# Ternary down tiles first, one wait fewer per column block, and another order in the last down product

**Profile.** One profiled execution on the slowest core, in us unless ns is written; L12 is line 12 of the kernel. 1 busy time (PEld: TensorE's weight loads), 2 busy tenths in 40 slices (PEclk: granted clock), 3 DMA queues, 4 the chain that ended last, 5 costly groups with the idle time before them and its releaser, 6 DMA issues.

```text
span 2038.1 us, 40475 instructions; the slowest of 8 cores (2017.0 to 2038.1 us)
## 1 busy us (share of the span) xinstructions
PE 1896.5 (93%) x14882; PEld 1025.8 (50%) x14882; DVE 1217.5 (60%) x1836; ACT 944.8 (46%) x1261; POOL 367.6 (18%) x444
## 2 busy tenths in 40 slices
PE   3699999899998787999999999999999999999997
PEld 3477777677776433444444444444444444444443
DVE  0265665777876648876556556556556556555553
ACT  1366667576765532335334434434434444344340
POOL 2011111122221127401111102102112112111110
PEclk9899999999998888999999999999999999999999
DMA  9989797577767624263562662652753653644636
GB/s 145 246 220 259 228 263 227 156 207 226 224 204 209 201 77 124 47 155 92 146 145 88 161 141 77 175 124 84 159 137 93 161 125 103 155 115 123 145 81 178
DMA packets 263264, 317.37 MB, mean 156 GB/s; under 512 B 176928, under 2 KB 205728, under 8 KB 258976
## 3 DMA queue, kind: packets, MB, share of 16 engines
q1 hardware_dynamic: 215328, 197.34, 36.9%
q0 software_dynamic: 47744, 117.45, 22.6%
HBM read 251.82 MB, written 37.75 MB: 142 GB/s over the span
## 4 chain that ended last, share of the span: by engine, by line
PE 85%; DMA 6%; DVE 4%; issue 3%; another core or an unknown queue 1%; ACT 1%; POOL 0%; SPq 0%; DVEq 0%; POOLq 0%; ACTq 0%
PE pb L779 24%; PE pb L842 16%; PE pb L600 10%; PE pS L779 7%; PE pb L613 5%; PE pb L714 4%; PE pb L724 3%; PE pD L842 3%; PE pS L842 3%; PE pD L779 2%; DMA wk_sb<-wk 2%; PE pb L647 1%; DMA w_hbm<-p0w 1%; DMA s1x<-s_hbm 1%
## 5 line engine op out<-in xcount | busy, mean ns | idle before, releaser
L842 PE MATMUL pb<-ring,hqT 128*128 128x512 fp8e4 x1536 | 418.6, 379 | 4.1 <-DVE ht L1061 4.1
L842 PEld LDWEIGHTS pb<-ring,hqT 128*128 128x128 f16 x1536 | 149.8, 98 | 189.3 <-issue 10.6
L779 PE MATMUL pb<-wgs,xA 128*128 128x512 fp8e4 x896 | 229.7, 378 | 7.6 <-DVE ht L1061 0.9
L536 POOL TENSOR_TENSOR ht<-ht,hq 128x512 f32<-128x512 f32 x112 | 141.6, 1265 | 499.9 <-ACT hq L1382 499.9
L1403 ACT ACTIVATE ht<-ht,cons,qm 128x1024 f32<-128x1024 f32 x128 | 148.5, 1231 | 96.0 <-DVE qm L1116 89.6
L1061 DVE TENSOR_TENSOR ht<-pb,ht 128x512 f32<-128x512 f32 x128 | 88.5, 692 | 154.9 <-ACT ht L1363 101.0
L779 PE MATMUL pb<-wus,xS 128*128 128x512 fp8e4 x672 | 172.5, 379 | 0.0
L600 PE MATMUL pb<-xTb,wq_sb 128*128 128x128 bf16 x2048 | 131.7, 230 | 43.6 <-DMA wq_sb<-wq 25.7
L1363 ACT ACTIVATE ht<-pb,cons,xsc 128x512 f32<-128x512 f32 x128 | 99.5, 777 | 150.9 <-PE pb L779 102.7
L1124 DVE TENSOR_SCALAR hq<-ht 128x1024 f16<-128x1024 f32 x128 | 95.0, 748 | 107.7 <-DMA hqT<-hq 77.4
L1096 DVE TENSOR_REDUCE amp<-ht 128x1 f32<-128x1024 f32 x128 | 154.9, 1210 | 1.8
(11 more groups left out here) (145 smaller groups left out, 3037.4 us busy)
## 6 DMA issues: line engine op xcount, KB each, us to landing
ring<-w_hbm SPq DMA_DIRECT2D x128, 512.0 KB, 4.7
x_c<-x SPq DMA_DIRECT2D x32, 512.0 KB, 6.9
s_hbm<-x_c SPq DMA_DIRECT2D x32, 512.0 KB, 6.0
p0in<-wg POOLq DMA_DIRECT2D x32, 512.0 KB, 6.9
p0in<-wu POOLq DMA_DIRECT2D x32, 512.0 KB, 6.4
p0in<-wd POOLq DMA_DIRECT2D x32, 512.0 KB, 5.2
s1x<-s_hbm SPq DMA_DIRECT2D x32, 512.0 KB, 3.6
r2t<-s_hbm SPq DMA_DIRECT2D x32, 512.0 KB, 5.1
```

The lines of the kernel that those rows point to most:

```text
L536: eng.tensor_tensor(hsl, hsl, gsc[p % 2], ALU.mult).then_inc(p_m1, 1)
L779: mm = eng.matmul(bank[:], xo[:, x0 + ic * 128:x0 + (ic + 1) * 128], wsb[:, w0 + ic * step:w0 + ic * step + 512], start=first and ic == 0, ...
L842: mm = eng.matmul(bk[r][:], hqT[k][:, kt * 128:(kt + 1) * 128], ring[l % 4][:, wo_:wo_ + 512], start=(kt == 0), stop=(kt == 31))
```

**Timings so far.**

- time, median of 3 runs: 2034.79 us (2031.06 to 2038.64)
- profiled execution, its own time: 2039.7 us
- its span, slowest core: 2038.1 us (cores 2017.0 to 2038.1)
- TensorE busy: 1896.5 us (93%)
- VectorE, ScalarE, GpSimd busy: 1217.5, 944.8, 367.6 us
- 0 to 60 us: TensorE busy, DMA: 23.36 us, 148 GB/s
- 60 to 120 us: 45.44 us, 246 GB/s
- 120 to 300 us: 176.18 us, 247 GB/s
- 440 to 760 us: 280.83 us, 192 GB/s, mean granted clock 0.94
- 760 to 820 us: 44.07 us, mean granted clock 0.89
- 1060 to 1500 us: 434.70 us, mean granted clock 1.00

**Task.**

```python
# x: (8, 4096, 1024); 16 heads of 64; INNER = 4096
def hla(x):                       # linear attention of second order, causal, a scan over t
    q, k, v = x @ W_q, x @ W_k, x @ W_v
    # per head and step:
    #   G += k (k . C_QV);  S_K += k k^T;  C_QV += q v^T;  o = q . (S_K C_QV - G)
    return o @ W_o

def weight_quant(w):              # ternary: -1, 0, 1 times the mean magnitude of the whole matrix
    s = 1 / clip(mean(abs(w)), 1e-5);  return clip(round(w * s), -1, 1) / s
def act_quant(x):                 # 8 bits per row
    s = 127 / clip(max(abs(x), -1), 1e-5);  return clip(round(x * s), -128, 127) / s
def bitlinear(x, w): return act_quant(x) @ weight_quant(w).T

x = layernorm(x + hla(x))
h = silu(bitlinear(x, w_gate)) * bitlinear(x, w_up)
y = layernorm(x + bitlinear(h, w_down))
```

**Change tried.** It reorders the ternary units so that the down tiles come first, gives them four output buffers (two for VectorE, two for ScalarE; two small tensors share their space with others), and moves their stores from SyncE's queue to GpSimd's, ahead of the load that takes the freed input buffer. The weight sums start one chunk later. GpSimd makes the differences `wT3` at other points. In stage two `p1` no longer waits for `v_m0`, `down` takes that wait (and `v_m1`) only before the second chunk's product, pair 1's blocks run the second chunk one block behind, and the last down product has an order of its own: first half of the contraction for all four banks, then bank by bank, with the vector work following each bank. Some roundings and scalings change place.

```diff
--- before.py
+++ after.py
@@ -42,9 +42,10 @@
 
 def unit_of(u):
 
-    if u < 64:
-        return u // 8 % 2, u % 8, u // 16
-    return 2, u - 64, 0
+    if u < 32:
+        return 2, u, 0
+    v = u - 32
+    return v // 8 % 2, v % 8, v // 16
 
 
 def sum_block(W3, k):
@@ -57,7 +58,7 @@
 
 def sums_at(i):
 
-    lo, hi = (min(max(k, 0), 14) * 48 // 14 for k in (i, i + 1))
+    lo, hi = (min(max(k - 1, 0), 13) * 48 // 13 for k in (i, i + 1))
     return range(lo, hi)
 
 
@@ -156,7 +157,7 @@
         d_wq, d_wk, d_wv, d_wo = sems("d_wq", 2), sems("d_wk", 2), sems("d_wv", 2), sems("d_wo", 2)
         d_xT = sems("d_xT", 2)
         d_x, d_s1 = sems("d_x", 3), sems("d_s1", 3)
-        d_p0, d_w8 = sems("d_p0_", NP0), sems("d_w8_", 2)
+        d_p0, d_w8 = sems("d_p0_", NP0), sems("d_w8_", 4)
         d_ps = sems("d_ps", NPS)
         d_s1l, d_xop = sem("d_s1l"), sems("d_xop", 2)
         d_ring, d_r2, d_y = sems("d_ring", 4), sems("d_r2_", 2), sems("d_y", 2)
@@ -222,8 +223,7 @@
         wo_sb = E1(nc.sbuf_tensor("wo_sb", [128, 8 * D], BF16))
         p0in = [E1(nc.sbuf_tensor(f"p0in{i}", [128, D], F32)) for i in range(NP0)]
         p0lo = E1(nc.sbuf_tensor("p0lo", [128, D], BF16))
-        p0w8 = [E1(nc.sbuf_tensor(f"p0w8_{i}", [128, D], FP8)) for i in range(2)]
-        p0acc = E1(nc.sbuf_tensor("p0acc", [128, 48], F32))
+        p0w8 = [E1(nc.sbuf_tensor(f"p0w8_{i}", [128, D], FP8)) for i in range(4)]
         p0sum = E1(nc.sbuf_tensor("p0sum", [128, 3], F32))
         x_c = [E1(nc.sbuf_tensor(f"x_c{i}", [C, D], F32)) for i in range(3)]
         xTb = [E1(nc.sbuf_tensor(f"xTb{i}", [128, 2 * D], BF16)) for i in range(2)]
@@ -243,7 +243,6 @@
         rstd = E1(nc.sbuf_tensor("rstd", [C, 2], F32))
         trium = E1(nc.sbuf_tensor("trium_sb", [C, 4 * C], BF16))
         ident = E1(nc.sbuf_tensor("ident_sb", [C, C], BF16))
-        ones = E1(nc.sbuf_tensor("ones", [128, 128], F32))
         p01.close()
 
         p2 = st.enter_context(ExitStack())
@@ -269,6 +268,8 @@
         gsc = [hq[i].ap().bitcast(F32) for i in range(2)]
 
 
+        p0acc = p0w8[3].ap().bitcast(F32)[:, 0:48]
+        ones = p0lo.ap().bitcast(F32)[:, 0:128]
         psum_in = [t.ap().bitcast(F32)[:, k * 2048:(k + 1) * 2048]
                    for t in (wgs, wus) for k in range(4)][:NPS]
         NSQ = sum(on_act(u) for u in range(96))
@@ -282,11 +283,19 @@
             return ((s_w8 if on_act(u) else v_w8),
                     sum(on_act(u) == on_act(m) for m in range(u + 1)))
 
+        def w8_buf(u):
+
+            return (2 if on_act(u) else 0) + (unit_done(u)[1] - 1) % 2
+
+        def w8_uses(u):
+
+            return (unit_done(u)[1] + 1) // 2
+
         def w8_out(u):
 
             wi, b, ss = unit_of(u)
             if wi == 2:
-                return p0w8[u % 2][:]
+                return p0w8[w8_buf(u)][:]
             return (wgs, wus)[wi][:, (ss * 8 + b) * D:(ss * 8 + b + 1) * D]
 
 
@@ -298,10 +307,11 @@
             e.wait_ge(v_w8, 96 - NSQ)
             for i in range(3):
                 e.wait_ge(d_s1[i], 16 * ((32 - i + 2) // 3))
-            for i in range(2):
-                e.wait_ge(d_w8[i], 16 * 16)
-
-        UNITS_OF_PIECE = [[unit_done(16 * (p // 2) + k) for k in (13, 14, 15)]
+            for u in range(32):
+                if u + 6 >= 32:
+                    e.wait_ge(d_w8[w8_buf(u)], 16 * w8_uses(u))
+
+        UNITS_OF_PIECE = [[unit_done(32 + 16 * (p // 2) + k) for k in (13, 14, 15)]
                           for p in range(8)]
 
 
@@ -314,14 +324,6 @@
                 e.wait_ge(d_s1[c % 3], 16 * (c // 3))
                 eng.dma_start(out=x_c[c % 3][:], in_=x_d[c * C:(c + 1) * C, :]
                               ).then_inc(d_x[c % 3], 16)
-
-            def w8_stores(i):
-                for u in quants_at(i):
-                    if u >= 64:
-                        ws, wn = unit_done(u)
-                        e.wait_ge(ws, wn)
-                        eng.dma_start(out=w8_hbm[:, (u - 64) * D:(u - 63) * D],
-                                      in_=p0w8[u % 2][:]).then_inc(d_w8[u % 2], 16)
 
             def load(c):
                 if c > 0:
@@ -383,7 +385,6 @@
                     e.wait_ge(v_nm, i)
                     eng.dma_start(out=s1_hbm[(i - 1) * C:i * C, :], in_=x_c[(i - 1) % 3][:]
                                   ).then_inc(d_s1[(i - 1) % 3], 16)
-                w8_stores(i)
                 if i + 2 < NC:
                     x_load(i + 2)
                 if i == NC - 3:
@@ -476,8 +477,13 @@
                     return
                 wi, b, ss = unit_of(u)
                 if u >= NP0:
-                    ws, wn = unit_done(u - NP0)
+                    done = u - NP0
+                    ws, wn = unit_done(done)
                     e.wait_ge(ws, wn)
+                    if done < 32:
+                        eng.dma_start(out=w8_hbm[:, done * D:(done + 1) * D],
+                                      in_=p0w8[w8_buf(done)][:]
+                                      ).then_inc(d_w8[w8_buf(done)], 16)
                 eng.dma_start(out=p0in[u % NP0][:],
                               in_=W3[wi][b * 128:(b + 1) * 128, ss * D:(ss + 1) * D]
                               ).then_inc(d_p0[u % NP0], 16)
@@ -548,20 +554,23 @@
                     w_load(d_wo, wo_sb, wo_d)
                     for k in range(NPS - 1):
                         sum_load(k)
+                if i == NC - 1:
+                    e.wait_ge(t_V, 2 * NC)
+                    e.wait_ge(t_K, 2 * NC)
+                    for u in (93, 94, 95):
+                        e.wait_ge(*unit_done(u))
+                    for t in range(5):
+                        make_T3(t)
                 if i >= 1:
                     rsqrt(i - 1)
                 pump(i)
                 if i == NC - 1:
-                    e.wait_ge(t_V, 2 * NC)
-                    e.wait_ge(t_K, 2 * NC)
-                    for u in (61, 62, 63):
-                        e.wait_ge(*unit_done(u))
-                    for t in range(6):
+                    for t in range(5, 11):
                         make_T3(t)
 
+            for t in range(11, 16):
+                make_T3(t)
             attention_done(e)
-            for t in range(6, 16):
-                make_T3(t)
             for t in range(16):
                 make_T4(t)
             for n in range(2, NP + 2):
@@ -758,7 +767,7 @@
 
                 return 8 * n + p - (1 if p == 0 else 2)
 
-            def quad_plain(n, p):
+            def quad_plain_0(n, p):
 
                 bk = SETS[(p + n) % 2]
                 q = last_user(n, p)
@@ -767,6 +776,11 @@
                 e.wait_ge(v_m0, q + 1)
                 plain(bk["a"], wgs, xA[0], p, t_g0)
                 plain(bk["c"], wus, xA[0], p, t_u0)
+
+            def quad_plain_1(n, p):
+
+                bk = SETS[(p + n) % 2]
+                q = last_user(n, p)
                 e.wait_ge(d_xop[1], 16 * (n + 1))
                 e.wait_ge(s_g1, q + 1)
                 e.wait_ge(v_m1, q + 1)
@@ -793,7 +807,6 @@
                 q = last_user(n, p)
                 e.wait_ge(s_g0, q + 1)
                 e.wait_ge(s_g1, q + 1)
-                e.wait_ge(v_m0, q + 1)
                 if q < 8 * NPL:
                     e.wait_ge(v_m1, q + 1)
                 if p == 1:
@@ -823,19 +836,49 @@
                 e.wait_ge(v_c, 8 * (n - NPL) + p + 1)
                 product(SETS[(p + n) % 2]["c"], xS4, 0, wus, at(p, 1), 1024, t_u0, False)
 
+            def down_last(m):
+
+                bk = SETS[(m + 1) % 2]
+                q = 8 * m + 7
+                e.wait_ge(s_g0, q + 1)
+                e.wait_ge(s_g1, q + 1)
+                e.wait_ge(v_m0, q + 1)
+
+                def part(k, dh, kt):
+                    l = 8 * m + kt // 4
+                    e.wait_ge(d_ring[l % 4], 16 * (l // 4 + 1))
+                    e.wait_ge(d_hT[place(m, k, kt // 8) % 8], 16 * (m + 1))
+                    wo_ = kt % 4 * 1024 + dh * 512
+                    return eng.matmul(bk["abce"[2 * k + dh]][:], hqT[k][:, kt * 128:(kt + 1) * 128],
+                                      ring[l % 4][:, wo_:wo_ + 512],
+                                      start=(kt == 0), stop=(kt == 31))
+
+                for kt in range(16):
+                    for k in range(2):
+                        for dh in range(2):
+                            mm = part(k, dh, kt)
+                    if kt % 4 == 3:
+                        mm.then_inc(t_dr, 1)
+                for k in range(2):
+                    for dh in range(2):
+                        for kt in range(16, 32):
+                            mm = part(k, dh, kt)
+                        mm.then_inc(t_dr, 1)
+
             def down(m, n):
 
                 bk = SETS[(m + 1) % 2]
                 q = 8 * n + (6 if m < n else 7)
                 e.wait_ge(s_g0, q + 1)
                 e.wait_ge(s_g1, q + 1)
-                e.wait_ge(v_m0, q + 1)
-                if q < 8 * NPL:
-                    e.wait_ge(v_m1, q + 1)
```

(73 more changed lines are left out.)

**Effect.** The edit saved 2.4% of the run time.

The changed kernel takes 1990.58 us (median of four runs, three of them from 1979.32 to 1993.09) against 2034.51 us (2031.06 to 2038.64). Its fourth run, at 2052.27 us, had one die at a lower clock and is left out of the ratio and of all comparisons. The ratio is 0.976, with a 95% interval of 0.9739 to 0.9782: about 49 us faster. The forecast was 2001 us, between 1984 and 2021. The profiled execution took 1993.09 us, with a span of 1991.6 us on the slowest core (cores 1959.9 to 1991.6).

The account below looks back on a forecast made before the run. The kernel was taken as bound by TensorE, busy for 93% of the span. Terms 18 + 5 - 6 + 6 + 4 + 3 + 3.5 = 33.5 us gave about 2001 us, between 1984 and 2021.

Parts of the forecast that it names:

- the dropped and the put-off waits: Stage two: dropping and deferring waits on VectorE gives 3 of 4.1 us over fourteen down products.
- The ternary stores: Stage one: down tiles wait 22.4 us for stores on SyncE's queue; buffers, prompt stores and moved work give 18, 5, minus 6.
- TensorE's waits for the residual: End of attention: VectorE late with the attention residual, TensorE waiting 17.8 and 9.0 us; 18 of 26.8 us taken back.
- 5 for the clock: Between 440 and 760 us: shorter TensorE gaps leave the granted clock high, giving 5 us more.
- new waits in the middle chunks: Chunks 14 to 19: a store now queues behind 512 KB loads, so some waiting returns, minus 6 us.
- The sums one chunk later: Start: three 1 MB sum loads leave the weights' arrival period; of a 7.6 us kT copy wait, 6 us counted.
- an earlier rounding of x: Rounding x earlier, with no stores ahead of its transpose, saves 4 of 6.1 us.
- GpSimd's moved differences: GpSimd's five early differences end about when the reciprocal root is wanted; nothing charged.
- The split last product: Kernel end: hides the first half of the tail's residual and statistics, about 3.5 us with the 2.5 of statistics.

Follow-up runs that it names:

- the passage alone: Kernel before with only x rounding earlier, two h roundings later, GpSimd differences moved, pair 1's second chunk one block behind: 2028.69 us, ratio 0.9957.

**Why the forecast range held, and which of its steps were wrong.**

The kernel became 49 us faster (ratio 0.976, 0.9739 to 0.9782); 33.5 were forecast. The main cause is a wait in stage two. At the start of six of the eight column blocks of a pair of chunks, TensorE waited for a multiplication of VectorE that reads another PSUM bank than the block's first product writes. With this wait dropped and the one before the down products put off, and nothing else changed, the kernel took 2013.84 us against 2039.9 (ratio 0.987, 0.9847 to 0.9894), and each pair from the third on went from 78.29 to 76.59 us: 24 us, half of the gain. The other parts, each made alone, gave ratios of 0.9937 (weight sums one chunk later), 0.9966 (ternary tiles) and 0.9957 (passage to stage two). The product of the four ratios is 0.9732, and all four together, without the new order of the last product, measured 0.9751 (0.973 to 0.9772). So the parts are nearly independent.

Below, "earlier" is the mean over the eight cores in one profiled execution of each kernel, unless it is said otherwise. Such a figure is uncertain by a few us.

**The waits before column blocks: the step that failed by most. They were priced by the list of waits, which hides them.** The forecast took 3 us for the dropped and the put-off waits together, from the 4.1 us that the list gives before fourteen down products. Measured: 24 us. The down products gave just 3.0 of it. The 84 column blocks (six in each of fourteen pairs), which the forecast put at nothing, gave 21.3 us, 0.25 us each. The list has 0.9 us for them, because it counts a wait only where TensorE is idle, and a matmul of 379 ns modelled length overlaps the next start 216 ns later. A step of 0.46 us between matmul starts, in place of 0.216, thus hardly appears in it. The recorded weight loads do not overlap in this way: their starts were 0.645 us apart at the beginning of such a block in place of 0.216, always 0.12 us after VectorE's multiplication had ended, and their row on the page held 132.8 us of idle time, 46.6 of it put down to "issue". With the waits changed it was 105.8, with nothing under "issue". A regular stage that takes longer than its own step count is the other sign: a pair has 352 matmuls, at 0.216 us each 76.0 us, and took 78.3. The Trainium skill, "TensorE: Matmul & The Clock Gate", section "Step-by-step: what each phase is for", says that weight loads are pulled ahead of running matmuls. The trace agrees: after the change the first weight load of a block runs 0.21 us ahead of its matmul, and before the change, held by the wait, only 0.03.

**The ternary stores: right that they stalled, wrong about which wait would end, and too much counted.** The forecast took 18 us from TensorE's waits for the residual that VectorE adds, added 5 for the clock and subtracted 6 for new waits in the middle chunks, 17 us in all. Made alone, the part gave a ratio of 0.9966 (0.9937 to 0.9995), 7 us, and an end 11.3 us earlier in the profiled execution. VectorE's waits for stores did end: 20.2 us before and 6.9 with the part alone. But TensorE's waits for the residual did not shrink, 25.2 us before and 25.6 with the part, since what they lost behind chunk 25 (4.9 us) they gained between chunks 15 and 25 (4.6). What ended behind chunk 25 was a wait of 7.2 us for ScalarE's copy of the transposed k, which had itself waited 11.7 us for stores and no longer did; the forecast had no term for it. The clock moved in the forecast direction: between chunks 25 and 31 the granted clock stood at 0.50 for 35.0 us before and for 14.5 us with the part. How many us that gave was not measured apart from the shorter idle time. The subtracted 6 us were real with down tiles first (7.3 us lost by chunk 25) and absent with the old order. With the old order kept, and only four buffers and the other queue, the ratio was 0.9934 (0.9908 to 0.996) and stage two began 10.6 us earlier, against 12.5 with the order too. The order itself is not shown to gain anything in the timed runs.

**The sums one chunk later: the right wait, a size too small.** 6 us were forecast, from a wait of 7.6 us for ScalarE's copy of the transposed k, which a sum held up. That wait did end. The timed runs give a ratio of 0.9937 (0.9913 to 0.9962), about 13 us and at least 8. The one traced execution, the slowest of the four compared, ended only 6.0 us earlier, of 9.4 won by chunk 0; in the mean over the cores it was 3.6 us slower than its kernel's average, and the traced execution before 2.1 us faster than its own. So the agreement of that figure with the forecast is luck.

**The passage to stage two: a size near, by a reason that was missed.** The forecast gave 4 us for an earlier rounding of x, from a wait of 6.1 us for its transpose, and charged nothing for GpSimd's moved differences. With the passage alone changed, the first down product came 7.8 us earlier (ratio 0.9957, 0.9942 to 0.9971), but that wait stayed at 6.2 us, and at 5.1 in the changed kernel. Two larger terms of opposite sign stand in its place. Before, GpSimd's differences ran while VectorE rounded h, and four roundings took 9.61 us instead of four times 0.69; TensorE waited 8.31 us for the multiplication behind them. With the differences earlier and only two roundings ahead of the multiplication, a rounding takes 0.69 us. But in the run with the passage alone, the earlier differences met the last ternary tiles and one operation took 7.02 us instead of 1.28, which made chunk 31 6.2 us late. How the 14.0 us that the passage then wins divide between differences, roundings and order was not measured one by one; the 8.31 us wait is the largest single piece that the trace shows, and the granted clock stood at 0.50 for 1.7 us there in place of 15.8. In the changed kernel no ternary operation took over 1.29 us on any core. The differences cost something else there: GpSimd's reciprocal root of chunk 30 came 2.1 to 5.3 us after its input, in place of 0.2. The Trainium skill, "SBUF — State Buffer", section "Who interferes with whom", states that VectorE and GpSimd share a pair of ports under an exclusive lock, taken by VectorE operations with two SBUF inputs or in a two-port mode. The trace agrees for the ternary operation with two SBUF inputs (1.28 to 7.02 us) and for the multiplication with one input in PSUM, which stays at 0.68 us beside the same GpSimd work. The rounding, with one input in SBUF, stretches too (0.69 to 2.5 us); that it runs in a two-port mode no trace here shows.

**The split last product: no gain.** 3.5 us were forecast. Between TensorE's last weight load and the end of the span 2.8 us were saved (10.3 instead of 13.1, although the end of the program itself grew by 1.5), but the product itself took 2.1 to 8.0 us longer. Its second half asks for the last two blocks of down weights within 3.5 us of its start, and the last of them is issued only 0.5 us after that start, when the first half has freed its buffer. With the old order of the last product put back, the changed kernel took 1987.95 us, the same within the intervals (0.973 to 0.9772 against 0.9739 to 0.9782), and the stretch from the last product's start to the end took 42.1 us against 41.7. The step that failed looked only at the work behind TensorE and not at what the new order asks of the transfers.

That the time fell inside the range is in part luck. The wait term was too small by 21 us, and in the timed runs the sums and the passage gave more than forecast too. The ternary part, counted with 17 us where 7 (timed) to 11 (traced) were measured, and the last product, with 3.5 where 0.4 were, balanced a part of it.

**What to carry to other kernels.**

In a regular stage, compare the time of one period with its number of matmuls times their step, before reading lists of waits: a difference is a wait, even if the list shows next to nothing, and the weight loads' row shows where. A wait belongs immediately before the instruction that uses what it guards: 0.25 us lost in each of 84 blocks were 21 us here. A fall of one engine's waits, as VectorE's for the stores, doesn't say which wait of TensorE ends by it; ask which engines shared the cause. Where VectorE and GpSimd work at the same time, look for operations longer than their own median, and when an order of accumulation is changed so that results end one by one, ask how much earlier it wants its last operands. And a part's gain is read from several timed runs beside the trace, since one traced execution can be off by several us.

**What the runs showed of the hardware that was not expected.**

- With the passage alone changed, a VectorE operation of 1.28 us with two SBUF inputs took 7.02 us beside a row of five GpSimd operations of 2.0 us each. It started together with the third of them and ended 1.1 us after the fifth, so it was held for longer than one of them. On the eight cores it took 6.8 to 8.8 us. In the kernel before, roundings of 0.69 us took 1.8 to 2.6 us each beside such a row.
- Between the landing of the last store and the end of the span lay 1.4 us in the kernel before, 2.9 us in the changed one and 4.0 us in the kernel before with only four buffers and the ternary stores on GpSimd's queue, its order of tiles kept. GpSimd's last instruction, a DRAIN, took 5.34, 6.89 and 7.96 us in them. Only the kernels with 32 more transfers on GpSimd's queue show it. Why their order matters stays open.
- In the changed kernel's last product TensorE stalled twice for weights. On three of eight cores, with stalls of 3.7, 4.2 and 5.5 us together, the granted clock then stood at 0.50 (1.2 GHz) for 3.4, 6.8 and 6.8 us. On the other five, with 2.5 to 3.2 us together, it stayed at 1.00 (2.4 GHz) up to TensorE's last matmul.
